# Where VectorE and ScalarE do their small steps inside a chunk of a gated graph layer

### Which function is being tuned?

```python
agg = adj @ x                              # (8192, 8192) @ (8192, 128)
msg = relu(agg @ W_msg.T + b_msg)
gi, gh = msg @ W_ih.T + b_ih, x @ W_hh.T + b_hh
r = sigmoid(i_r + h_r); z = sigmoid(i_z + h_z)
n = tanh(i_n + r * h_n)
y = x + (1 - z) * n + z * x
out = (y - mean(y)) / sqrt(var(y) + 1e-5)  # by row
```

### What does the change do?

The piece of a chunk with all four blocks split is now its first and no longer its last; the blocks that DVE subtracts are now one each in pieces 0, 1 and 2 of a chunk (before: 0, 1 and 3). DVE's subtraction for piece 0 comes after the third transposition, those for pieces 1 and 2 after the fourth; the step for the candidate moves from piece 10 to 11, the closing steps and the row statistics stand behind the last subtraction of pieces 11 and 15. ACT's copies follow the rounding of their own piece; its last tanh is at piece 10, and its normalisation stands behind the rounding of piece 0 of the next tile. POOL's small steps move from piece 13 to 14.

```diff
     def split_blocks(s):
-        return PER if s % PER == PER - 1 else SPLIT
+        return PER if s % PER == 0 else SPLIT
     def pool_blocks(s):
-        return (2, 2, SPLIT, SPLIT)[s % PER]
+        return (SPLIT, 2, 2, SPLIT)[s % PER]
...
# VectorE
-            def lows(t, s, first):
-                for back in range(LAG, LAG + 2):
...
+            def low_now(t, s, first):
+                if s % PER >= LAG:
+                    subtract_low(t, s - LAG, pool_blocks(s - LAG), first)
+            def low_after(t, s, first):
+                if s % PER == PER - 1:
+                    subtract_low(t, s - 1, pool_blocks(s - 1), first)
...
-                if s == 10:
+                if s == 11:
                     ve.wait_ge(gated, u + 1)
                     ve.wait_ge(n_mm, u + 1)
                     nc.vector.tensor_tensor(mixed, ps_n[:, :], mixed, ALU.add).then_inc(cand_in, 1)
-                if s == 11:
                     ve.wait_ge(z_done, u + 1)
...
+            def finish(u, s):
+                if s == 11:
                     ve.wait_ge(cand_done, u + 1)
...
-                if s == 14:
+                if s == 15:
                     ve.wait_ge(sum_turned, u + 1)
...
                     turn(t, s, False)
-                    lows(t, s, False)
+                    low_now(t, s, False)
                     gru(t - 1, s)
+                    low_after(t, s, False)
+                    finish(t - 1, s)
                     early(t, s)
...
# ScalarE
             def copy_highs(t, s, first):
...
+                for b in vector_blocks(s):
+                    copy_high(t, s, b, first)
...
+                if s == 10:
                     act.wait_ge(cand_in, u + 1)
...
-                if s == 15:
...
+            def norm(u):
+                act.wait_ge(shift_done, u + 1)
+                for h in range(QUADS):
+                    nc.scalar.activation(y[:, h, :], ps_m[:, h * D:(h + 1) * D], ACT.Identity,
+                                         bias=shift[:, h:h + 1], scale=rstd[:, h:h + 1]).then_inc(normed, 1)
...
-                    for s in range(PIECES):
+                    for s in range(1, PIECES):
...
+                    round_high(t + 1, 0, False)
+                    copy_highs(t + 1, 0, False)
+                    norm(t - 1)
...
# GpSimd
             def gru(u, s):
-                if s == 13:
+                if s == 14:
                     pool.wait_ge(moments_done, QUADS * (u + 1))
...
# TensorE
-                    nc.tensor.matmul(ps[:, :], x_whole[:, s // PER, s % PER, :], turned[:, s % RING, SPLIT, :],
+                    nc.tensor.matmul(ps[:, :], x_whole[:, s // PER, s % PER - 1, :], turned[:, s % RING, SPLIT, :],
```

More of the change, by code:

```diff
@@ L121, in gated_graph_layer @@
         turned = sb("turned", [P, RING, PER, ROWS])
-        highs = [sb(f"high{k}", [P, split_blocks(PER - HALVES + k) * ROWS], f32r) for k in range(HALVES)]
-        lows_of = [sb(f"low{k}", [P, split_blocks(PER - HALVES + k) * ROWS], f32r) for k in range(HALVES)]
+        highs = [sb(f"high{k}", [P, split_blocks(k) * ROWS], f32r) for k in range(HALVES)]
+        lows_of = [sb(f"low{k}", [P, split_blocks(k) * ROWS], f32r) for k in range(HALVES)]
         x_high = sb("x_high", [P, TILES, SPLIT * D], f32r)
@@ L318, in split_x @@
                                       x_split[:, x_tiles(q), 0:SPLIT * D]).then_inc(x_high_done, 1)
-                last = (q + 1) * PER - 1
-                nc.vector.tensor_copy(x_high_last[:, q, :], x_split[:, last, SPLIT * D:]).then_inc(x_high_done, 1)
+                full = q * PER
+                nc.vector.tensor_copy(x_high_last[:, q, :], x_split[:, full, SPLIT * D:]).then_inc(x_high_done, 1)
                 nc.vector.tensor_copy(x_whole[:, q, :, :],
-                                      x_split[:, last - SPLIT:last, SPLIT * D:]).then_inc(x_whole_done, 1)
+                                      x_split[:, full + 1:full + PER, SPLIT * D:]).then_inc(x_whole_done, 1)
                 if low_by_vector(q):
                     ve.wait_ge(x_high_done, 2 * (q + 1))
-                    nc.vector.tensor_tensor(x_low_last[:, q, :], x_split[:, last, SPLIT * D:],
+                    nc.vector.tensor_tensor(x_low_last[:, q, :], x_split[:, full, SPLIT * D:],
                                             x_high_last[:, q, :].bitcast(fp32), ALU.subtract).then_inc(x_low_done_ve, 1)
@@ L486, in _ @@
                 turn(0, s, True)
-                lows(0, s, True)
+                low_now(0, s, True)
+                low_after(0, s, True)
                 early(0, s)
@@ L491, in _ @@
                     turn(t, s, False)
-                    lows(t, s, False)
+                    low_now(t, s, False)
                     gru(t - 1, s)
+                    low_after(t, s, False)
+                    finish(t - 1, s)
                     early(t, s)
-            for s in range(PIECES - LAG, PIECES):
-                for b in vector_blocks(s):
-                    subtract_low(TILES - 1, s, b, False)
             last_gru()
@@ L667, in _ @@
                     act.wait_ge(bias_done, 3)
+            next_chunk(1, 0, False)
+            round_high(1, 0, False)
+            copy_highs(1, 0, False)
             with act.Fori(1, TILES - 2, 2) as pair:
@@ L682, in _ @@
                 early(TILES - 1, s)
+            norm(TILES - 2)
             last_gru()
@@ L704, in split_low @@
             def split_low(q):
-                last = (q + 1) * PER - 1
+                full = q * PER
                 pool.wait_ge(x_high_done, 2 * (q + 1))
-                nc.gpsimd.tensor_tensor(x_low_last[:, q, :], x_split[:, last, SPLIT * D:],
+                nc.gpsimd.tensor_tensor(x_low_last[:, q, :], x_split[:, full, SPLIT * D:],
                                         x_high_last[:, q, :].bitcast(fp32), ALU.subtract).then_inc(x_low_done_pool, 1)
@@ L780, in products @@
                     rhs = highs[s % HALVES][:, b * ROWS:(b + 1) * ROWS]
-                    nc.tensor.matmul(ps[:, :], x_block(x_low, x_low_last, s, b), rhs, start=False, stop=False)
+                    nc.tensor.matmul(ps[:, :], x_block(x_low, x_low_last, s, b), rhs,
+                                     start=start and b == 0 and split_blocks(s) == PER, stop=False)
                     last = nc.tensor.matmul(ps[:, :], x_block(x_high, x_high_last, s, b), rhs, start=False, stop=False)
```

### What does the profiler show before the change?

The page is one execution under the profiler, slowest core; times in us unless marked ns, Lnnn a source line. Parts: engine busy times, 40 slices in busy tenths (PEclk is TensorE's granted clock), DMA queues, the critical chain, the costliest instruction groups (busy, mean ns, idle before and its releaser), DMA issues.

```text
span 898.8 us, 12427 instructions
## 1 busy us (share of the span) xinstructions
PE 861.6 (96%) x3372; PEld 624.9 (70%) x3372; DVE 784.6 (87%) x738; ACT 612.3 (68%) x647; POOL 785.2 (87%) x330
## 2 busy tenths in 40 slices
PE   4789999999999999999999999999999999999995
PEld 2457676777777777777777776777777777777774
DVE  4698798989989889898989989898998989899883
ACT  1366767777777777677767766777777677777772
POOL 3579889899999989999998999899899989989992
PEclk9999999999999999999999999999999999999998
DMA  9999999899999999999999999999999899999920
GB/s 259 353 353 341 303 316 342 298 335 318 330 330 355 330 300 342 329 318 335 333 342 314 326 337 300 338 351 340 319 334 320 296 349 335 337 315 338 330 72 24
DMA packets 151742, 281.68 MB, mean 313 GB/s; under 512 B 5032, under 2 KB 18735, under 8 KB 151727
## 3 DMA queue, kind: packets, MB, share of 16 engines
q1 hardware_dynamic: 78454, 144.98, 49.9%
q10 hardware_dynamic: 73272, 136.52, 45.5%
HBM read 277.29 MB, written 4.19 MB: 313 GB/s over the span
## 4 chain that ended last, share of the span: by engine, by line
PE 77%; DVE 7%; DMA 5%; issue 4%; ACT 3%; POOL 2%; ACTq 2%; DVEq 0%; POOLq 0%
PE ps_even L781 9%; PE ps_even L782 9%; PE ps_even L793 9%; PE ps_odd L781 9%; PE ps_odd L793 9%; PE ps_odd L782 8%; PE ps_even L776 8%; PE ps_odd L776 7%; DVE turned L348 4%; DMA raw<-in_adj 4%; ACT high L545 2%; POOL low L699 2%; DMA raw<-in_x 1%; DVE low L356 1%; PE ps_m L833 1%
## 5 line engine op out<-in xcount | busy, mean ns | idle before, releaser
L699 POOL TENSOR_TENSOR low<-turned,high 128x1024 fp32r<-128x1024 f32 (+1 forms) x256 | 753.9, 2964 | 81.6 <-ACT high L545 28.1
L348 DVE STREAM_TRANSPOSE turned<-raw 128x2048 f32<-128x2048 f32 x256 | 581.5, 2290 | 81.4 <-DMA raw<-in_adj 78.8
L545 ACT ACTIVATE high<-turned 128x1536 fp32r<-128x1536 f32 (+1 forms) x256 | 407.8, 1593 | 167.0 <-POOL low L699 73.1
L781 PE MATMUL ps_even<-high,x_low 128*128 128x512 f32 x384 | 192.1, 500 | 4.7 <-ACT high L545 4.7
L781 PE MATMUL ps_odd<-high,x_low 128*128 128x512 f32 x384 | 192.3, 501 | 3.1 <-ACT high L545 3.1
L555 ACT ACTIVATE ps_high<-high 128x512 f32<-128x512 f32 x192 | 115.7, 602 | 82.9 <-DVE low L356 75.9
L782 PE MATMUL ps_even<-high,x_high 128*128 128x512 f32 x384 | 151.2, 394 | 0.0
L782 PE MATMUL ps_odd<-high,x_high 128*128 128x512 f32 x384 | 151.0, 393 | 0.0
L356 DVE TENSOR_TENSOR low<-turned,ps_high 128x512 fp32r<-128x512 f32 x192 | 124.7, 649 | 1.8 <-ACT ps_high L555 1.8
L793 PE MATMUL ps_odd<-low,x_high 128*128 128x512 f32 x384 | 109.2, 393 | 1.2 <-POOL low L699 1.2
L793 PE MATMUL ps_even<-low,x_high 128*128 128x512 f32 x384 | 109.3, 392 | 0.1
(11 more groups left out here) (145 smaller groups left out, 603.4 us busy)
## 6 DMA issues: line engine op xcount, KB each, us to landing
raw<-in_adj SPq DMA_DIRECT2D x126, 1024.0 KB, 12.5
raw<-in_adj ACTq DMA_DIRECT2D x126, 1024.0 KB, 13.4
rows<-in_x SPq DMA_DIRECT2D x16, 256.0 KB, 11.0
out<-work SPq DMA_DIRECT2D x15, 256.0 KB, 9.3
raw<-in_x ACTq DMA_DIRECT2D x8, 256.0 KB, 10.0
raw<-in_x SPq DMA_DIRECT2D x8, 256.0 KB, 9.2
raw<-in_adj ACTq DMA_DIRECT2D x4, 512.0 KB, 13.8
raw<-in_adj SPq DMA_DIRECT2D x4, 512.0 KB, 13.3
```

The lines of the kernel that those rows point to most:

```text
L348: nc.vector.transpose(dst, src).then_inc(piece_turned, 1)
L545: nc.scalar.activation(highs[s % HALVES][:, 0:n * ROWS], turned[:, s % RING, 0:n, :].rearrange("p b r -> p (b r)"), ACT.Copy).then_inc(hig ...
L699: nc.gpsimd.tensor_tensor(lows_of[s % HALVES][:, 0:n], turned[:, s % RING, :, :].rearrange("p b r -> p (b r)")[:, 0:n], highs[s % HALVES][ ...
L781: nc.tensor.matmul(ps[:, :], x_block(x_low, x_low_last, s, b), rhs, start=False, stop=False)
```

### How fast was the old version?

| | before |
|---|---|
| median of 3 runs | 900.34 us |
| the profiled execution | 900.61 us |
| its span | 898.8 us |
| PE busy | 861.6 us (96%) |
| DVE busy | 784.6 us (87%) |
| POOL busy | 785.2 us (87%) |
| ACT busy | 612.3 us (68%) |
| DVE's wait for the chunks' transfers | 78.8 us |
| chain of work that ended last | PE 77%, DVE 7%, DMA 5%, issue 4%, ACT 3% |

### Faster or slower?

Run time went up by 13.4%.

The changed kernel takes 1017.77 us (median of 6 runs, 1016.04 to 1023.02) against 899.25 us for the kernel before, measured beside it: the ratio is 1.1337, 95% interval 1.1298 to 1.1377. It is 118.5 us slower, some 1.9 us for each of its 64 chunks.

A forecast was written before the change was run, and what follows sets the result against it. PE was taken to bound the loop, idle about 0.4 us a tile, 6 us over 15 tiles; getting about half back, 3 to 4 us, from 899.25 us gave 897 us, 8 times in 10 between 890 and 907.

The forecast's parts named there:

- PE bounds the loop: Message-product loop: PE idles about 0.4 us a tile, 6 us over 15 tiles, so the gain is at most 5 to 8 us.
- DVE frees the slot 0.6 us sooner: DVE's transpositions in a chunk: one subtraction between them, not two, lets SyncE issue the next chunk 0.6 us earlier.
- chunks land a little sooner: Chunk loads in the loop: less jitter, giving PE back about half of its idle time, 3 to 4 us.
- The strongest way to the other side: Chunk heads: ScalarE issues 1.2 us late, PE waits for four-block rounding; 0.15 us at 60 heads, 909 us; slower 0.33.

### Why was the prediction wrong?

The prediction was 897 us, faster, with 890 to 907 as its range; the kernel took 1017.8. The steps, one by one.

*PE bounds the loop, with some 6 us of idle time, so 5 to 8 us is all there is to gain.* This held for the kernel before (52.5 us of work in 52.9 us a tile). It limits a gain and says nothing of a loss. DMA was not far from its limit either: at 13.1 us a chunk of 4.19 MB it had to move 320 GB/s, and 362 GB/s is the mean of the slices of the loop in which both queues were moving.

*DVE frees the slot 0.6 us sooner, and more in chunks with gate steps.* This held: over 48 chunks it is 9.8 us in the mean from a chunk's first transposition to the end of the fourth, where it was 10.9.

*So chunks land a little sooner.* This is the step that failed. A chunk is in only when both its halves are, and the change put ScalarE's issue behind its copy of piece 2, which waits for a subtraction that now follows the fourth transposition. SyncE issued sooner, but ScalarE 1.0 us after it in the mean, where the two had been 0.02 us apart in the mean. The loads of ScalarE landed 17.8 us after their issue (13.4 before), those of SyncE 12.3 (12.5 before).

*The strongest way to the other side: ScalarE issues about 1.2 us later, and PE waits for the four-block rounding at each chunk's head; 0.15 us at each of 60 heads, 909 us.* The right place was named, and its price was too small by more than a factor of ten: the loss is about 1.9 us a chunk. The price of 0.15 us came from no measurement, and it would fit a half that merely lands late by about as much as it is issued late. That is not what happened. With loads of both queues in flight 374 GB/s were moved, with loads of one 208 to 210 (in the two stretches of 2 us shown for the changed kernel), and a half issued over 0.45 us behind the other began to move only 5.3 to 6.1 us after its issue. Then one queue works alone, the other alone after it, and one queue was alone for about 334 us of the loop where it had been 108. In these stretches of the changed kernel 220 GB/s were moved in the mean, and 362 where both queues moved in the kernel before; by these two rates 226 us more of one queue alone lose some 89 us. That is an estimate from the traces, of 118 us in all; the rest isn't divided further.

*The main cause of the loss is that ScalarE's half of each chunk is issued out of step with SyncE's.* With ScalarE's issue alone put ahead of its copy, everything else as changed, the kernel took 917.95 us instead of 1017.77. With both engines' issues put behind the copy, 0.55 us apart, it took 1016.81 us, and with the two tied to one event, later still, 923.18. The old kernel with its ScalarE issue moved behind a rounding, and nothing of the change in it, took 963.04 us.

*The new order of DVE and ScalarE as such* (the four-block piece first, subtractions after the fourth transposition, the normalisation in the next tile) costs at most some 2%, by which the two changed kernels with the halves nearly in step (917.95 and 923.18 us) still trail. In the first DVE waits only 16.2 us for loads (78.8 before the change), but 76.7 us for ACT's copies ahead of its subtractions (1.8 before), so the new order has a wait of its own. Part of the 2% can have other reasons: in the first ScalarE is still late in 10 of 48 chunks, in the second all loads go out over a microsecond after the slot is free, and the DMA engines stood idle for about 30 us of the loop for about 17 before. No kernel with every load both early and in step was run, so whether that order alone gains or loses is open.

Open too is why the later half starts so late. The order of the four issues doesn't decide it: with SyncE's second transfer held back to the time of ScalarE's first the kernel took 1034.20 us. Nor does work left in its own queue explain it: in the changed kernel ScalarE's queue was still moving the chunk before for the first 3.1 us of that wait, in the mean, but where ScalarE issued ahead of its copy and still came over 0.45 us late (8 of 48 chunks), its queue was empty 0.3 us after the issue and the half began only 5.3 us after its issue, both in the mean. A 1 MB transfer took about 6 us whether the other queue was moving or not (medians by kernel 5.9 to 6.5 us beside the other queue, 5.5 to 6.2 with the other quiet; single ones 4.6 to 10.7), so a half that starts one transfer late can stay one behind. What holds it at the start no trace here shows.

### What carries over to other kernels?

When a buffer is filled by transfers from two engines, look at the time of issue on both, not only at the event that frees the buffer: an instruction moved ahead of one engine's issue is a change to the load. Let one event release both issues, with nothing in front of either: with both behind ScalarE's copy, on one event, the kernel took 923 us, and with the two half a microsecond apart, one of them earlier, 1017 us. And a "busy" DMA engine isn't a full one: read the GB/s and the queues' shares beside it, and where the queues take turns, ask what set them out of step.

### What did the runs show of the hardware?

Where both queues moved, the loads of the kernel before moved 362 GB/s in the mean; in 2 us stretches with one queue alone, 200 to 222 GB/s were moved in the changed kernel and in the one with both issues behind the copy, with all 16 DMA engines shown busy: 96.3% of their time went to ScalarE's queue (q10) in a stretch at 208 GB/s, 54.1% and 51.8% to the two queues in one at 374.

The lower rate is not the limit of a queue. SyncE's store of the last tile but one, 256 KB from all 128 partitions, ran on its queue (q1) with the other empty. The issue, and the queues from 997.0 to 997.6 us of the kernel after:

```profile
996.02 0.37 SPq L273 DMA_DIRECT2D out<-work  x1
```

```profile
DMA packets 114, 0.22 MB, mean 365 GB/s; under 512 B 7, under 2 KB 7, under 8 KB 114
...
q1 hardware_dynamic: 114, 0.22, 96.3%
```

One queue moved 365 GB/s here. It differs from the loads in its direction and in its shape: each load goes to 32 partitions, SyncE's to partitions 0 to 63 and ScalarE's to 64 to 127. Which of the two makes the difference is not shown, as no load of such a chunk over all 128 partitions was run.

The Trainium skill, "DMA: Bandwidth & Descriptors", section "Issuing engines are not separate DMA queues", has it that transfers started by several engines run on the same 16 DMA engines and interleave, and that issuing from several saves only the time of issuing. That they share the engines agrees with the trace (the shares of the two queues add up to about 106%). The second part these loads can't test: two queues moved 374 GB/s for 208 of one, but they also wrote to two halves of the partitions, and the store moved 365 on one.

PE's clock fell after PE had idled, in the stretch read. In the kernel after, PE ended at 457.95 us and began again at 461.34; its granted clock over the stretches that followed (busy us and count of PE, PEld, DVE, ACT, POOL; clock, DMA share, GB/s):

```profile
458.00:460.00 2.00, 0.00 (x0) 0.00 (x0) 2.00 (x2) 0.62 (x1) 0.00 (x0) 1.00 1.06 371
460.00:462.00 2.00, 0.66 (x3) 0.57 (x4) 2.00 (x2) 1.97 (x3) 0.55 (x1) 1.00 1.06 345
462.00:464.00 2.00, 2.00 (x7) 1.56 (x6) 2.00 (x2) 2.00 (x5) 2.00 (x1) 0.56 1.05 357
```

In the slow stretch (0.50 is 1.2 GHz, part of the time here) products start 0.42 us apart, and later, at 1.00 (2.4 GHz), 0.23 us, as these lines of PE's timeline show:

```profile
462.48 0.63 PE L785 MATMUL ps_odd<-high,x_low 128*128 128x512 f32 x1
462.90 0.63 PE L787 MATMUL ps_odd<-high,x_high 128*128 128x512 f32 x1
...
474.53 0.39 PE L785 MATMUL ps_odd<-high,x_low 128*128 128x512 f32 x1
474.76 0.40 PE L787 MATMUL ps_odd<-high,x_high 128*128 128x512 f32 x1
```

It comes and goes with the late chunks: over the whole run the mean granted clock is 0.971 for 0.994 before, and 0.990 with ScalarE's issue put ahead of its copy, the rest as changed.
